# One fixed table of six PSUM banks for turned states, products and convolution sums

## What was changed

The three rings become one set of six banks. A table, made when the program is built, gives every use the bank that is expected to be left first, by an estimate of the step in which it is left; each use waits for the engine that emptied the use before it in that bank. The convolution is summed in the bank that its product came in, so that bank is left only when VectorE has done the convolution. All four tiles are turned right behind the first piece of the step. Code for a path that was switched off (`SHIFTED`) goes.

```diff
-BANKS = 2
-TURNED = 3
+BANKS = 6
...
+def order_of(j, m):
+
+    pieces = [piece for piece in at_step(j, m) if name_and_number(piece)[0] in EMPTIED]
+    return pieces[:1] + list(range(TB)) + pieces[1:]
...
-    def __init__(self, uses, by_act):
-        self.by_act = by_act
-        self.bank = len(uses) % BANKS
-        self.last = uses[-BANKS] if len(uses) >= BANKS else None
-        uses.append(self)
+    def __init__(self, last_of, left):
+        self.bank = min(range(BANKS), key=lambda bank: last_of[bank].left if last_of[bank] else -1)
+        self.last = last_of[self.bank]
+        self.left = left
+        last_of[self.bank] = self
...
+def left_at(step, name, place):
+
+
+    if name == "h":
+        return step + (1.5 if place < RING else 2) if (step + 1) % NST else step + 1
+    if name == "x":
+        return step + 2
+    if name == "turn":
+        return step + (place + 2) / TB
+    if name in EMPTIED_BY_DVE:
+        return step + 1
+    return step + (1.4 if place == 0 else 1.9)
...
     da = [ps(f"da{i}", [P, BLK]) for i in range(RING)]
-    hT = [ps(f"hT{s}", [P, HT * P]) for s in range(TURNED)]
-    conv_sum = ps("conv_sum", [P, BLK])
     banks = [ps(f"bank{i}", [P, BLK]) for i in range(BANKS)]
...
     def turned_in(j, m, t):
-        return hT[(j * SUMS + TB * m + t) % TURNED]
+        return banks[STATE_USES[j, m, t].bank]
...
-            def take(at, i=0):
-
-                use = at.uses[i]
-                if use.last is not None:
-                    pe.wait_ge(act_emptied if use.last.by_act else dve_emptied, use.last.place + 1)
+            def take(use):
+
+                last = use.last
+                if last is not None and last.kind == "h":
+                    pe.wait_ge(sum_done, last.place)
+                elif last is not None and last.kind == "x":
+                    pe.wait_ge(conv_step, last.summed)
+                elif last is not None:
+                    pe.wait_ge(act_emptied if last.kind == "act" else dve_emptied, last.place + 1)
                 return banks[use.bank]
...
-                    for piece in mine[:1]:
-                        piece_of("body", j, piece)
-                    turn_h(j, m, range(0, TURNED))
-                    for piece in mine[1:]:
-                        piece_of("body", j, piece)
-                    turn_h(j, m, range(TURNED, TB))
+                    for piece in order_of(j, m):
+                        if piece in range(TB):
+                            turn_h(j, m, piece)
+                        else:
+                            piece_of("body", j, piece)
...
                 nc.scalar.copy(xpad[:, e % RING, :, TAPS - 1:], rows)
-                if section == "body" or e:
-                    act.wait_ge(conv_step, at.block * ((TAPS - 1) * DT) + (TAPS - 1) * e)
-                nc.scalar.mul(conv_sum[:], banks[at.bank][:], ch[:, e, W0 + TAPS - 1:W0 + TAPS]).then_inc(act_emptied, 1)
+                nc.scalar.mul(banks[at.bank][:], banks[at.bank][:], ch[:, e, W0 + TAPS - 1:W0 + TAPS]).then_inc(act_emptied, 1)
...
-                part = conv_sum[:].rearrange("p (b l) -> p b l", b=BB)
+                part = banks[at.bank][:].rearrange("p (b l) -> p b l", b=BB)
```

More of the change, by code:

```diff
@@ L93, in at_step, with sums @@
     return [piece for piece in LINE[m] if runs(j, piece)]
-class Use:
-    def __init__(self, uses, by_act):
-        self.by_act = by_act
-        self.bank = len(uses) % BANKS
-        self.last = uses[-BANKS] if len(uses) >= BANKS else None
-        uses.append(self)
+def sums(j, m, t):
+    return (j * STEPS + m) * TB + t + 1
+def order_of(j, m):
+    pieces = [piece for piece in at_step(j, m) if name_and_number(piece)[0] in EMPTIED]
+    return pieces[:1] + list(range(TB)) + pieces[1:]
+class Use:
+    def __init__(self, last_of, left):
[3 more added lines that the diff above has]
+        last_of[self.bank] = self
     def filled(self, full, emptied):
@@ L107, in filled @@
         self.place = emptied
[L110 to L116, removed]
-    full, emptied = 0, {True: 0, False: 0}
[L118 to L134, removed]
+def left_at(step, name, place):
[8 more added lines that the diff above has]
+    return step + (1.4 if place == 0 else 1.9)
@@ new lines, with banks_used @@
+SECTIONS = [("ahead", 0, [(m, AHEAD[m:m + 1]) for m in range(len(AHEAD))])]
+SECTIONS += [("body", j, [(m, order_of(j, m)) for m in range(STEPS)]) for j in range(NBLK)]
+SECTIONS += [("after", NBLK, [(m, AFTER[m:m + 1]) for m in range(len(AFTER))])]
+def banks_used():
+    last_of = [None] * BANKS
+    of, of_state = {}, {}
+    full, emptied = 0, {True: 0, False: 0}
+    for section, j, steps in SECTIONS:
+        for m, todo in steps:
+            step = j * STEPS + m - (len(AHEAD) if section == "ahead" else 0)
+            for place, piece in enumerate(todo):
+                if section == "body" and piece in range(TB):
+                    use = Use(last_of, left_at(step, "h", piece))
+                    use.filled(None, sums(j, m, piece))
+                    use.kind = "h"
+                    of_state[j, m, piece] = use
+                    continue
+                name, i = name_and_number(piece)
+                if name not in EMPTIED:
+                    continue
+                if name in HALVED and i % 2:
+                    uses = of[section, j, piece] = of[section, j, f"{name}{i - 1}"]
+                    uses[0].left = left_at(step, name, place)
+                else:
+                    count = HT if name == "turn" else 1
+                    uses = of[section, j, piece] = [Use(last_of, left_at(step + (name in HALVED), name, d if name == "turn" else place))
+                                                    for d in range(count)]
+                if name in HALVED and i % 2 == 0:
+                    continue
+                by_act = name in EMPTIED_BY_ACT
+                for use in uses:
+                    use.filled(full, emptied[by_act])
+                    use.kind = "x" if name == "x" else "act" if by_act else "dve"
+                    if name == "x":
+                        use.summed = (TAPS - 1) * ((0 if section == "ahead" else j + 1) * DT + i + 1)
+                    full += 1
+                    emptied[by_act] += 1
+    return of, of_state
@@ L137, in step_of @@
 def step_of(piece):
     return next(m for m, pieces in enumerate(LINE) if piece in pieces)
-USES_OF = uses_by_piece()
+USES_OF, STATE_USES = banks_used()
 class Place:
@@ L154, in __init__ @@
             self.full = use.number
-            if use.by_act:
+            if use.kind != "dve":
                 self.act = use.place
@@ L158, in __init__ @@
                 self.dve = use.place
[L161 to L183, removed]
 def turned_bc(block):
@@ L191 @@
 STREAMED = {"x", "z", "out", "xa", "w"}
-STREAM = [(section, j, piece) for section, j, pieces in SECTIONS for piece in pieces
-          if name_and_number(piece)[0] in STREAMED]
+STREAM = [(section, j, piece) for section, j, steps in SECTIONS for _, todo in steps for piece in todo
+          if piece not in range(TB) and name_and_number(piece)[0] in STREAMED]
 TILE_OF = {use: n for n, use in enumerate(STREAM)}
@@ L265, in mamba @@
     xam = x2_sb[:, 1, :]
-    stage = sb("stage", [P, len(SHIFTED), HT * P]) if SHIFTED else None
     ids_i = x2_sb[:, 0, 0:BATCH].bitcast(I32)
@@ L326, in mamba @@
     sum_done = sem("sum_done")
-    scaled = {t: sem(f"scaled{t}") for t in SHIFTED}
-    added = {t: sem(f"state_added{t}") for t in SHIFTED}
     c_copied = sem("c_copied")
@@ L332, in mamba @@
     DBX0, SCAN0 = RING * HT, HT
-    ADDED = 16
     SKIP0, Y0 = 1, HT
@@ L448, in _ @@
         def _(pe):
-            def take(at, i=0):
-                use = at.uses[i]
-                if use.last is not None:
-                    pe.wait_ge(act_emptied if use.last.by_act else dve_emptied, use.last.place + 1)
+            def take(use):
[6 more added lines that the diff above has]
+                    pe.wait_ge(act_emptied if last.kind == "act" else dve_emptied, last.place + 1)
                 return banks[use.bank]
             def cond(at, c):
-                bank = take(at)
+                bank = take(at.uses[0])
                 pe.wait_ge(x_full, at.block * (32 * CONDS) + 32 * (c + 1))
@@ L486, in rank_proj @@
                 if part == 0:
-                    take(at)
+                    take(at.uses[0])
                 for d in range(part * HT, part * HT + HT):
@@ L520, in turn @@
             def turn(at, half):
-                pe.wait_ge(sum_done, sums_by_dve(at.block - 1, STEPS - 1, TB - 1) if half else sums_by_dve(at.block, NST - 1, TB - 1))
+                pe.wait_ge(sum_done, sums(at.block - 1, STEPS - 1, TB - 1) if half else sums(at.block, NST - 1, TB - 1))
                 for d in range(HT):
-                    bank = take(at, d)
+                    bank = take(at.uses[d])
                     for t in range(TB):
@@ L617, in piece_of, with turn_h @@
```

(31 more changed lines are left out.)

## The computation

```python
xc = silu(sum(conv1d_w[:, k] * xp[:, k:k + l, :] for k in range(4)))  # of in_proj's x half
delta = softplus(dt_r @ dt_proj_w.T + dt_proj_bias)
def step(h, inp):                                # over the tokens of a sequence
    delta_t, B_t, C_t, x_t = inp
    dA = exp(delta_t[..., None] * A)
    h = h * dA + (delta_t * x_t)[..., None] * B_t[:, None, :]
    return h, einsum('bdn,bn->bd', h, C_t)       # sum over the 16 states
...
y = (y + xc * D_param) * silu(z)
out = y @ out_proj_w.T
```

## Where the time went without the edit

| | before |
|---|---|
| median of 3 runs | 2017.18 us (2013.88 to 2018.59) |
| profiled execution: time, span | 2018.3 us, 2016.5 us |
| busy over the span: TensorE, VectorE, ScalarE, GpSimd | 85%, 73%, 40%, 52% |
| granted TensorE clock, mean | 0.904 |
| ahead of the loop | 0 to about 110 us |
| loop over the four blocks | about 110 to about 1140 us |

### Profiler output for the unedited kernel

The page is one execution under the profiler, slowest core; times in us unless marked ns, Lnnn a source line. Parts: engine busy times, 40 slices in busy tenths (PEclk is TensorE's granted clock), DMA queues, the critical chain, the costliest instruction groups (busy, mean ns, idle before and its releaser), DMA issues. The chain is left out here.

```text
span 2016.5 us, 28338 instructions
## 1 busy us (share of the span) xinstructions
PE 1707.2 (85%) x7908; PEld 1247.5 (62%) x7908; DVE 1481.7 (73%) x1981; ACT 804.5 (40%) x1190; POOL 1054.7 (52%) x823
## 2 busy tenths in 40 slices
PE   3857778598788888886867888999979999999998
PEld 2335444464445554445544454777869998999997
DVE  0379999999899999999999950567725566656564
ACT  0456556466566465564564421100012323323222
POOL 0069559787489595697886753000014443434343
PEclk9967988699898789996988879999989999999999
DMA  4212211222113222122222243211216665665664
GB/s 97 70 44 57 71 42 43 69 81 89 63 59 121 61 72 89 58 75 78 63 84 62 85 141 115 67 63 63 86 37 139 159 162 140 154 163 129 163 170 69
DMA packets 131940, 184.19 MB, mean 91 GB/s; under 512 B 23313, under 2 KB 81441, under 8 KB 128609
## 3 DMA queue, kind: packets, MB, share of 16 engines
q1 hardware_dynamic: 109200, 132.52, 20.6%
q0 software_dynamic: 17856, 44.85, 11.5%
q10 hardware_dynamic: 4720, 4.86, 0.9%
HBM read 277.64 MB, written 38.15 MB: 157 GB/s over the span
## 5 line engine op out<-in xcount | busy, mean ns | idle before, releaser
L1093 POOL TENSOR_TENSOR arena_kept<-arena_kept,b_all 128x512 f32<-128x512 f32 x512 | 638.0, 1277 | 251.1 <-DVE arena_kept L980 221.7
L980 DVE TENSOR_TENSOR_SCAN arena_kept<-da,arena_kept 128x512 f32<-128x512 f32 x512 | 597.7, 1205 | 36.8 <-ACT da L834 13.0
L631 PE MATMUL hT<-ident_kept,arena_kept 128*128 128x128 f32 x2048 | 329.7, 310 | 185.6 <-DVE yacc L998 111.9
L834 ACT ACTIVATE da<-arena_kept,a_neg 128x504 f32<-128x504 f32 x512 | 345.8, 684 | 318.4 <-DVE arena_kept L980 314.9
L631 PEld LDWEIGHTS hT<-ident_kept,arena_kept 128*128 128x128 f32 x2048 | 268.1, 159 | 298.7 <-DVE arena_kept L980 230.9
L998 DVE SCALAR_TENSOR_TENSOR yacc<-hT,c_now,yacc 128x512 f32<-128x512 f32 x480 | 333.4, 734 | 19.0 <-PE hT L631 17.9
L1997 POOL DMA_INDIRECT out<-y,slots_kept x76 | 132.1, 1738 | 268.5 <-issue 194.3
L478 PE MATMUL bank<-hid,wt 128*128 128x512 f32 x512 | 253.1, 643 | 6.4 <-ACT conv_sum L684 5.4
L478 PEld LDWEIGHTS bank<-hid,wt 128*128 128x128 f32 x512 | 102.4, 210 | 118.4 <-issue 109.4
L1633 POOL DMA_DIRECT2D slots_kept<-lists_kept x1 | 0.6, 568 | 252.2 <-DVE lists_kept L1583 252.2
L539 PE MATMUL bank<-skip,wt 128*128 128x512 f32 x256 | 126.7, 644 | 2.5 <-DVE skip L929 2.5
(11 more groups left out here) (218 smaller groups left out, 3181.6 us busy)
## 6 DMA issues: line engine op xcount, KB each, us to landing
w_up_kept<-in_up_T SPq DMA_DIRECT2D x76, 1408.0 KB, 6.1
w_dn_kept<-in_dn_T SPq DMA_DIRECT2D x76, 768.0 KB, 7.4
b_all<-bt_scratch SPq DMA_DIRECT2D x128, 256.0 KB, 3.6
wt<-in_in_T SPq DMA_DIRECT2D x64, 256.0 KB, 3.0
wt<-in_out_T SPq DMA_DIRECT2D x32, 256.0 KB, 3.0
x_in<-in_x_pad ACTq DMA_DIRECT2D x16, 256.0 KB
res<-in_x_pad SPq DMA_DIRECT2D x16, 256.0 KB, 4.1
x_scratch<-res SPq DMA_DIRECT2D x16, 256.0 KB, 2.0
```

What stands on the lines that cost most here:

```text
L631: mm = nc.tensor.transpose(turned_in(j, m, t)[:, d * P:(d + 1) * P], h[:, m % RING, d, t * P:(t + 1) * P], ident[:])
L834: nc.scalar.activation(out[:, :, 1:], rows[:, :, 1:], ACT.Exp, scale=a_neg[:, d, n:n + 1]) \
L980: nc.vector.tensor_tensor_scan(h[:, n % RING, i, :], da[i % RING][:], dbx[:, i, :], 0.0, ALU.mult, ALU.add).then_inc(scan_done, 1)
L1093: nc.gpsimd.tensor_tensor(dbx[:, i, :], u[:, d, :], b_all[:, m % RING, :], ALU.mult) \
```

## On the chip

New time over old: 1.0267, so slower.

The changed kernel takes 2071.05 us (median of 4 runs, 2067.86 to 2071.76) beside 2016.83 us: a ratio of 1.0267, 95% interval 1.025 to 1.0285, so 54 us slower.

A forecast was written before the change was run, and what follows sets the result against it. The prediction took VectorE to bound the kernel where the change acts. From 2017 us it took 10 us in the loop and 7 us ahead of it, giving 2000 us, range 1987 to 2011.

The forecast's parts named there:

- takes the bank that came free longest ago out of six: In the loop, the fourth tile turned earlier takes such a bank, removing waits where tile 3 stood behind a product; about 10 us.
- The gain ahead of the loop, 7 us: Ahead of the loop, ScalarE works ahead with sums in products' banks, VectorE sets the pace; path to first scan about 7 shorter.
- The gain in the loop, 10 us: In the state loop, the earlier fourth tile and six shared banks remove a third of VectorE's 32.4 us of waits.
- a third of three waits of VectorE: From 110 to 1100 us: 15.0 us before sums, 4.4 before scans, 13.0 for decays; a third is about 10 us.
- The strongest way to the other side: In the loop, banks held through convolutions delay products and decays; 13.0 us doubles, states wait; about 2042 us, chance of slower 0.07.

## Review

### Why the prediction was wrong

It forecast 2000 us, faster, and 2071 us came. The main cause is that the table puts every product ahead of the loop into one bank. It counts a never-used bank as left at step -1, but the steps ahead of the loop are numbered from -27 up, so the one bank already used always looks the earliest. With that single number changed and nothing else, the kernel took 2018.88 us beside 2017.36 before: 52 of the 54 us gone.

**How one bank costs 52 us ahead of the loop.** A tile's convolution is summed in the bank of its product. With one bank TensorE may not start the next product until ScalarE has read the bank and VectorE has ended the convolution. From the first to the last of eight convolution sums 70.6 us pass (54.7 to 125.3) instead of 24.0, 10.09 us per tile instead of 3.43. Three parts make up the 46.6 us more:

- Putting the kernel before into one bank ahead of the loop, with the sum in a bank of its own, cost 17 us, at 4.94 us per tile. So 7 x 1.51 = 10.6 us is the product no longer overlapping ScalarE's emptying.
- 7 x 2.38 = 16.7 us is the wait for VectorE (its start at 55.47 to TensorE's at 57.85).
- The other 19.3 us are TensorE's clock: the eight matmuls of a tile took 5.40 to 6.68 us where they took 3.70 in the kernel with only short waits, and the granted clock was 0.69 instead of 1.00. TensorE's busy time over the seven tiles bears this out, 45.29 against 25.90 us, 19.4 more.

Another 7.0 us came behind the tiles, where the smaller products of this part run in the same one bank; 6.1 us came there as well when the kernel before was put into one bank. The first convolution sum came 1.0 us earlier. That makes the 52.6 us by which the first scan starts later. The split of the wait and the clock is worked out from rows, not run apart.

The Trainium skill's page "Perfetto Trace Analysis", section "Matmuls", says that independent matmul groups should rotate through different PSUM banks, so that the emptying of one overlaps the next group's matmuls. The traces agree: 3.43 us per tile with the banks rotated, 4.94 with one.

**The step that failed first: "takes the bank that came free longest ago out of six".** That was the intent of the code, and the prediction took it for what the code does. With one bank in place of six ScalarE could not work ahead either, as the forecast had it. The table is fixed when the program is built, so working its first entries, the first two uses, would have shown it: -25.6 is below -1.

**The gain ahead of the loop, 7 us, was not there even with the table put right.** The prediction saw VectorE work 2.30 of every 3.44 us and took the one convolution sum for the limit. The limit was TensorE: a tile's eight matmuls start 0.43 us apart, 3.44 together, and TensorE was busy 23.67 of 24.5 us. With six banks in turn, convolutions in the products' banks, the sums still came every 3.43 us, and the first scan started 2.7 us earlier, 1.5 of them won before the first sum. ScalarE's wait of 2.28 us for TensorE at the second tile had stood in the same timeline.

**The gain in the loop, 10 us: near in size in most steps, but not by the waits it was counted from, and turned around in the middle of a block.** Of a block's 32 steps, steps 15 to 17 are where one half of the channels ends. Outside them the loop of the changed kernel is 13.5 us shorter. In them it is 17.6 us longer, since states of step 15 tie with other banks in the table: in blocks 1 and 2 two turned states and the product behind them share one bank. Tile 3 waited 3.88 us for the sum of tile 2, and the product for the sum of tile 3. Raising the time at which those states count as left by 0.1 of a step, on top of the first correction, brought 2003.00 us, 15.9 less, with 14.0 of the loop's 14.2 us in those three steps.

That 13.5 lies near 10 is in part luck. The prediction took a third of three waits of VectorE. Over the loop only that of the sums fell, from 17.3 to 3.4 us. That of the scans for a turned state rose from 4.4 to 14.4, and that for a late decay from 13.0 to 21.0. A wait that the prediction left out, that of the scans for GpSimd's inflow, fell from 12.9 to 6.5. What brought the 13.5 us was not taken apart: the order (tile 3 ahead of the later products) and the sharing of six banks came together in every run.

Nor does the 2003 us of the kernel with both corrections bear out the forecast of 2000. Its profiled span is 14.7 us below that of the kernel before: its first scan starts 3.3 us earlier, first to last scan is 7.2 us shorter, and what follows the last scan is 4.2 us shorter. The last of these the prediction did not name, and its cause stays open.

**The strongest way to the other side was half right.** It named the bank held until its convolution is done and TensorE in order behind it, but priced it in the loop, at 2042 us. Ahead of the loop, where the table left TensorE no other bank, holding it, with the slower clock that came of it, moved the first scan from 138.3 us (one bank, the sum in a bank of its own) to 175.0; with six banks in turn it cost nothing there. In the loop its signs are on record too. In the kernel with both corrections steps 15 to 17 still take 7.8 us more than before, and in block 1 a scan waits 4.40 us for a decay: ScalarE stands 8.86 us before a product whose matmuls began only when VectorE had ended the convolution that held the bank. How much of that wait is the held bank's was not run apart.

### What to carry to other kernels

When buffers are dealt out by a table made at build time, print the table and read its first and last entries: a default that is meant as "long ago" must lie below every real time, and an entry that ties at a boundary makes neighbours share a buffer. Keeping a buffer through one more stage can be free while other buffers stand ready, and is paid when none does. Here, ahead of the loop, it cost nothing that the traces show with six banks, and 37 us with one (first scan at 138.3 and 175.0 us). Before crediting a second buffer with shortening a period, add up the engine that feeds it: if that engine is busy the whole period, as TensorE was for 23.67 of 24.5 us here, nothing is to be had.

### What the runs showed of the hardware that was not expected

The loss fed on itself through TensorE's clock. With one bank and waits of 1.24 us between the groups of eight matmuls the granted clock stayed at 1.00 and a group took 3.70 us; with one bank and waits of 3.6 to 3.7 us it was 0.69 on average over the tiles, and the groups took 5.40 us at first and 6.63 to 6.68 us from then on. The two levels are 2.4 and 1.2 GHz, and the weight loads show them apart: they stood 0.43 us apart (0.19 us and 0.24 between) in the first of these kernels, at the higher, and 0.86 (0.34 and 0.52) in the slow groups of the second, at the lower. The higher level also came too late to be of use: in one period of the changed kernel the mean granted clock was 0.55 over the 6.60 us of matmuls (77.20 to 83.80) and 0.88 over the 3.60 us behind them, in which TensorE stood still.

The Trainium skill's page "TensorE: Matmul & The Clock Gate", Part 1, puts it so: "the default state is throttled, and activity releases the throttle." The traces agree, with 0.69 where TensorE waited 3.6 to 3.7 us ahead of every group of matmuls and 1.00 where the groups ran back to back.
